# Stacks filled from SBUF in one step, values and logits in one product: the first stage of a two-layer kernel

**Profile.** One profiled execution on the slowest core, in us unless ns is written; L12 is line 12 of the kernel. 1 busy time (PEld: TensorE's weight loads), 2 busy tenths in 40 slices (PEclk: granted clock), 3 DMA queues, 4 the chain that ended last, 5 costly groups with the idle time before them and its releaser, 6 DMA issues.

```text
span 854.3 us, 14654 instructions
## 1 busy us (share of the span) xinstructions
PE 705.5 (83%) x5097; PEld 359.5 (42%) x5097; DVE 638.5 (75%) x1395; ACT 450.4 (53%) x922; POOL 197.2 (23%) x195
## 2 busy tenths in 40 slices
PE   4428788797987999979899899999886899899980
PEld 1116323231232234423444344445333456799880
DVE  7534899899898998997777878577643496888724
ACT  4110324360763877725175377687875356287751
POOL 7900000000000000007231040311101057367670
PEclk9655768695896999977699699799978799599996
DMA  6998310100101010000132031211202301144435
GB/s 154 154 215 161 80 45 1 45 1 11 33 7 53 2 54 3 3 1 2 40 79 60 25 77 39 58 45 33 57 2 99 99 31 49 57 60 69 61 32 151
DMA packets 58810, 47.98 MB, mean 56 GB/s; under 512 B 5745, under 2 KB 52465, under 8 KB 58257
## 3 DMA queue, kind: packets, MB, share of 16 engines
q1 hardware_dynamic: 47986, 37.31, 17.8%
q0 software_dynamic: 10752, 9.73, 7.7%
HBM read 27.89 MB, written 18.94 MB: 55 GB/s over the span
## 4 chain that ended last, share of the span: by engine, by line
PE 50%; DVE 22%; DMA 10%; ACT 6%; issue 6%; POOL 4%; SPq 2%; ACTq 0%; POOLq 0%; DVEq 0%
PE bank L1614 15%; PE bank L1599 12%; DVE part_max L1152 8%; PE bank L1580 5%; DMA acc_d<-arena,add_to 5%; ACT arena L961 3%; DMA k_d<-arena 3%; PE bank L1541 2%; PE bank L1531 2%; PE bank L1603 2%; POOL in_segment L856 2%; PE bank L1584 2%; PE bank L1713 1%; POOL acc_d L893 1%; PE bank L1565 1%
## 5 line engine op out<-in xcount | busy, mean ns | idle before, releaser
L961 ACT ACTIVATE arena<-bank 128x512 f32<-128x512 f32 (+3 forms) x640 | 295.7, 538 | 213.0 <-PE bank L1599 161.8
L1152 DVE TENSOR_REDUCE part_max<-bank 128x1 f32<-128x512 f32 (+3 forms) x640 | 353.6, 604 | 62.8 <-PE bank L1580 35.5
L1580 PE MATMUL bank<-k_stack,q_stack 60*128 60x512 bf16 (+3 forms) x640 | 201.3, 408 | 57.7 <-DVE part_max L1152 37.0
L1599 PE MATMUL bank<-q_stack,k_stack 60*128 60x512 bf16 (+3 forms) x640 | 170.2, 377 | 15.4 <-ACT arena L961 9.9
L1614 PE MATMUL bank<-arena,v_aug 128*32 128x512 f32 (+3 forms) x1280 | 157.1, 564 | 0.6
L1599 PEld LDWEIGHTS bank<-q_stack,k_stack 60*128 60x128 bf16 x640 | 44.9, 95 | 170.6 <-ACT arena L961 149.1
L1580 PEld LDWEIGHTS bank<-k_stack,q_stack 60*128 60x128 bf16 x640 | 53.4, 97 | 121.1 <-DVE part_max L1152 91.3
L856 POOL DMA_INDIRECT in_segment<-cand_at_d,row_of x16 | 15.3, 954 | 306.2 <-DVE segment_of L1244 301.7
L1584 PE MATMUL bank<-hide_q,ident_b 64*128 64x128 bf16 x512 | 70.9, 242 | 0.0
L893 POOL DMA_INDIRECT acc_d<-arena,add_to x39 | 60.7, 1556 | 36.8 <-ACT arena L1041 29.3
L873 POOL DMA_INDIRECT sums_d<-arena,token_of x16 | 25.5, 1592 | 149.4 <-DVE arena L1259 133.4
(11 more groups left out here) (262 smaller groups left out, 827.7 us busy)
## 6 DMA issues: line engine op xcount, KB each, us to landing
arena<-in_fc_dram SPq DMA_DIRECT2D x32, 256.0 KB, 2.8
q_stack<-q_d SPq DMA_DIRECT2D x8, 384.0 KB, 7.5
rows_d<-arena SPq DMA_DIRECT2D x3, 890.5 KB, 6.8
lay1b<-rows_d SPq DMA_DIRECT2D x13, 205.5 KB, 2.8
acc_d<-zeros SPq DMA_DIRECT2D x2, 1088.0 KB, 5.3
q_stack<-in_w_dram SPq DMA_DIRECT2D x1, 2048.0 KB, 9.2
arena<-acc_d SPq DMA_DIRECT2D x8, 256.0 KB, 4.9
q_d<-arena SPq DMA_DIRECT2D x4, 384.0 KB, 8.2
```

The lines of the kernel that those rows point to most:

```text
L961: act.activation(probsT[:, n % NP, lo:QC], bank[2 + n % 3][:, lo:QC], ACT.Exp).then_inc(probsT_ready, 1)
L1152: dve.reduce_max(part_max[:, k % 3, j % 2 * (G // 2) + j // 2, a, kc:kc + 1], bank[MAX_BANKS[n % 3]][:, 0:w], AX.X).then_inc(max_read, 1)
L1580: mm = pe.matmul(bank[MAX_BANKS[n % 3]][:, 0:w], q_stack[rows, c, slot, P * a:P * (a + 1)], k_stack[rows, g, QC * kc:QC * kc + w], start=T ...
L1599: mm = pe.matmul(bank[2 + n % 3][:, lo:QC], k_stack[rows, g, P * kt:P * (kt + 1)], q_stack[rows, c, slot, lo:QC], start=True, stop=True)
```

**Old kernel.**

| what | before |
|---|---|
| median of 3 executions | 861.05 us |
| lowest to highest | 853.79 to 862.04 us |
| the profiled execution: its own time | 856.12 us |
| the profiled execution: span of the trace | 854.3 us |
| mean granted TensorE clock | 0.835 |
| busy: TensorE / VectorE / ScalarE / GpSimd | 705.5 / 638.5 / 450.4 / 197.2 us |
| moved by transfers | 47.98 MB, 56 GB/s over the span |

**Reference program.**

```python
xn = layernorm(x)                                  # (2048, 128)
q, k, v = xn @ Wq + bq, xn @ Wk + bk, xn @ Wv + bv # 16, 4 and 4 heads of width 8
scores = q @ k.T / sqrt(8) + slope * (key - query), causal
s = softmax(scores) @ v @ Wo + bo
xr = xn / rms(xn) * norm_weight
logits = xr @ router_weight.T + router_bias        # (2048, 16)
probs = softmax(logits); idx = top_k(logits.T, 128)
y = gelu(xr[idx] @ fc1 + b1) @ fc2 + b2            # gated by probs, added up by token
x = x + s * silu(y_of_tokens)
# the second layer: a recurrence over time, and 8 experts with two of them for each token
```

**Modification.** The part buffers become three. A chunk's query parts go by twelve transfers of 64 KB from `q_part` straight into `q_stack` on SyncE's queue; the key parts go by six transfers of 24, 16 and 8 rows, twice, straight into `k_stack`, issued by ScalarE, for which the key weights are laid out three times, so that `k_part` holds 96 partitions. A chunk's stacks are full after these 18 transfers; the third buffer is used again by chunk 3 once chunk 0's are in. Values and logits of a token tile come from one product with 48 columns, made in the first stage for two chunks at a time, and their VectorE work and the exponential of the logits are in the first stage too, where they were side work of the main loop. The constant rows are issued by SyncE; `v_aug` is cleared before the statistics; the position rows come after the first normalisation. The zeros for `sums_d`, the table of the experts (behind them on GpSimd's queue), and the first expert weights start when all four stacks are in; the shared weights of layer two are loaded at the seventh `turn_max`.

```diff
-FIRST_COLS ... ("Wq", D), ("Wk", KVH * DH)
+FIRST_COLS ... ("Wq", D), ("Wk", 3 * KVH * DH)
-SIDE = ("v", "route", "turn_max", "turn_out", "routeT", ...)
+SIDE = ("turn_max", "turn_out", "routeT", ...)
-    early = [("v", c) for c in range(NCH)] + [("route", 0), ("probs", 0), ("routeT", 0)]
+    early = [("routeT", 0), ("probs", 0)]
+        PARTS_BUF = 3
+        PAIR_W = KD + E0
+        STACK_LOADS = 16 * 2 * (3 + PRODUCTS)
 # sync
+            sp.wait_ge(const_rows_ready, 1)
+            sp.dma_start(rows_d.rearrange("n (a b) -> a n b", a=TT), const_rows).then_inc(const_rows_out, 16)
...
+            sp.wait_ge(const_rows_out, 16)
+            for half in range(2):
+                sp.dma_start(k_stack[HALF * half:HALF * half + BIAS_ROWS, :, :],
+                             rows_d.unsqueeze(1).broadcast_to([BIAS_ROWS, KVH, T])).then_inc(const_in, 16)
             for c in range(NCH):
                 sp.wait_ge(parts_ready, c + 1)
-                first = 0
-                for n in (3, 2, 1):
...
-                sp.wait_ge(parts_out[c], 96)
                 for half in range(2):
...
+                    for p, a in enumerate((0, 1, 2, 0, 1, 0)):
+                        at = HALF * half + BIAS_ROWS + DH * p
+                        sp.dma_start(q_stack[at:at + DH, c, :, :], q_part[HALF * half:HALF * (half + 1), i, a, :]
+                                     ).then_inc(stack_in[c], 16)
+            for c in range(NCH):
+                sp.wait_ge(stack_in[c], STACK_LOADS)
...
 # gpsimd
+            for c in range(NCH):
+                pool.wait_ge(stack_in[c], STACK_LOADS)
             pool.dma_start(sums_d.rearrange("(a p) w -> p a w", p=P),
 # scalar, take_qk
-                    act.wait_ge(parts_out[c - 2], 96)
+                    act.wait_ge(parts_ready, c - 1)
+                if c >= PARTS_BUF:
+                    act.wait_ge(stack_in[c - PARTS_BUF], STACK_LOADS)
...
+            def load_k(c):
+                act.wait_ge(parts_ready, c + 1)
+                for half in range(2):
+                    at = HALF * half + BIAS_ROWS
+                    for b in range(3):
+                        rows = DH * (3 - b)
+                        act.dma_start(k_stack[at:at + rows, :, QC * c:QC * (c + 1)],
+                                      k_part[0:KD * (3 - b), c % PARTS_BUF, b, :]).then_inc(stack_in[c], 16)
+                        at += rows
...
             for c in range(NCH):
-                act.wait_ge(parts_out[c], 96)
+                act.wait_ge(stack_in[c], STACK_LOADS)
 # vector, first stage
             parts(0)
             dve.wait_ge(weights_in, 16)
+            normalise_chunk(2)
+            parts(1)
+            values_and_logits(0)
+            normalise_chunk(3)
+            parts(2)
+            parts(3)
+            values_and_logits(1)
 # tensor, first stage
+                if c % 2 == 1:
+                    pe.wait_ge(rwT_ready, 1)
+                    if c > 1:
+                        pe.wait_ge(values_logits_read, c // 2)
+                    for a in range(2 * TPC):
+                        t = TPC * (c - 1) + a
+                        mm = pe.matmul(bank[6][:, PAIR_W * a:PAIR_W * (a + 1)], xnT[:, P * t:P * (t + 1)], Wv_rwT,
+                                       start=True, stop=True)
+                    mm.then_inc(values_logits_ps, 1)
 # tensor, main loop
-                        pe.wait_ge(stack_in[c], 16 * 4)
+                        pe.wait_ge(stack_in[c], STACK_LOADS)
```

More of the change, by code:

```diff
@@ L62 @@
 MAX_BANKS = (0, 1, 7)
-SIDE = ("v", "route", "turn_max", "turn_out", "routeT", "token_of", "take", "hidden", "y", "attnT", "s0", "xn1")
+SIDE = ("turn_max", "turn_out", "routeT", "token_of", "take", "hidden", "y", "attnT", "s0", "xn1")
 def columns(*sizes):
@@ L189, in run @@
                 self.rows_in[n] = self.sync + 2.2
-            elif kind == "route":
-                self.logits = self.on_vector(0, 1.8)
             elif kind == "token_of":
@@ L326, in two_layers @@
         bank = [ctx.enter_context(nc.psum_tensor(f"bank{i}", [P, QC], F32)) for i in range(8)]
-        q_d = scratch("q_d", (NCH, PRODUCTS, D, QC), BF16)
-        k_d = scratch("k_d", (NCH, PRODUCTS, KVH * DH, QC), BF16)
         bias_d = scratch("bias_d", (NCH, BIAS_ROWS, H, QC), BF16)
@@ L355, in two_layers @@
         slopes, chunk_start = (first_w[0:NCH * H, FIRST_COLS[name]] for name in ("slope", "chunk_start"))
-        bk = first_w[0:KVH * DH, FIRST_COLS["bk"]]
-        rw_raw, nw_col, hid_bias, Wv, Wo, bo_rows, nw_rows, rb_rows, gw, gb_rows, decay, first = (
-            rest_w[:, REST_COLS[name]] for name in ("rwT", "nw_col", "hid_bias", "Wv", "Wo", "bo_rows", "nw_rows",
+        bk = first_w[0:3 * KVH * DH, FIRST_COLS["bk"]]
+        rwT, nw_col, hid_bias, Wo, bo_rows, nw_rows, rb_rows, gw, gb_rows, decay, first = (
+            rest_w[:, REST_COLS[name]] for name in ("rwT", "nw_col", "hid_bias", "Wo", "bo_rows", "nw_rows",
                                                     "rb_rows", "gw", "gb_rows", "decay", "first"))
@@ L363, in two_layers @@
         bqs = sb("bqs", [D, 1])
-        rwT = sb("rwT", [D, E0])
+        Wv_rwT = rest_w[:, REST_COLS["Wv"].start:REST_COLS["rwT"].stop]
         ident = sb("ident", [P, P])
@@ L421, in part @@
             return v if len(shape) == 1 else v.rearrange("p (a b) -> p a b", a=shape[0])
+        PARTS_BUF = 3
         q_f, q_rest = part(0, 2, QC), part(1024, 2, QC)
-        q_part = part(2048, 1536).bitcast(BF16).rearrange("p (i a t) -> p i a t", i=2, a=3)
+        q_part = part(2048, PARTS_BUF * 768).bitcast(BF16).rearrange("p (i a t) -> p i a t", i=PARTS_BUF, a=3)
         KD = KVH * DH
-        k_f, k_rest = part(3584, 2, QC)[0:KD], part(4608, 2, QC)[0:KD]
-        k_part = part(5632, 1536)[0:KD].bitcast(BF16).rearrange("p (i a t) -> p i a t", i=2, a=3)
+        k_f, k_rest = part(4352, 2, QC)[0:3 * KD], part(5376, 2, QC)[0:3 * KD]
+        k_part = part(6400, PARTS_BUF * 768)[0:3 * KD].bitcast(BF16).rearrange("p (i a t) -> p i a t", i=PARTS_BUF, a=3)
         NB = NCH * H
-        bias_rows = part(7168, 3072)[0:NB].bitcast(BF16).rearrange("p (r t) -> p r t", r=BIAS_ROWS)
-        positions_f, pos_f, pos_rest = (part(10240 + QC * i, QC)[0:NB] for i in range(3))
+        bias_rows = part(8704, 3072)[0:NB].bitcast(BF16).rearrange("p (r t) -> p r t", r=BIAS_ROWS)
+        positions_f, pos_f, pos_rest = (part(11776 + QC * i, QC)[0:NB] for i in range(3))
         x_route = part(14336, TT, D)
@@ L519, in two_layers @@
         parts_ready = sem("parts_ready")
-        parts_out = [sem(f"parts_out{c}") for c in range(NCH)]
+        values_logits_ps = sem("values_logits_ps")
+        values_logits_read = sem("values_logits_read")
         slope_parts = sem("slope_parts")
@@ L531, in two_layers @@
         probs_ready = sem("probs_ready")
+        const_rows_ready = sem("const_rows_ready")
         const_rows_out = sem("const_rows_out")
@@ L643, in _ @@
                              bias_d[:, :, hs, :].rearrange("c r s t -> r c (s t)")).then_inc(bias_in, 16)
+            sp.wait_ge(const_rows_out, 16)
+            for half in range(2):
+                sp.dma_start(k_stack[HALF * half:HALF * half + BIAS_ROWS, :, :],
+                             rows_d.unsqueeze(1).broadcast_to([BIAS_ROWS, KVH, T])).then_inc(const_in, 16)
             for c in range(NCH):
                 sp.wait_ge(parts_ready, c + 1)
-                first = 0
-                for n in (3, 2, 1):
[L649 to L655, removed]
-                sp.wait_ge(parts_out[c], 96)
-                for half in range(2):
[L658 to L665, removed]
+                i = c % PARTS_BUF
+                for half in range(2):
+                    for p, a in enumerate((0, 1, 2, 0, 1, 0)):
[4 more added lines that the diff above has]
+                sp.wait_ge(stack_in[c], STACK_LOADS)
             def clear_for_layer1(n):
@@ L702, in _ @@
                         clear_for_layer1(n - 1)
+                    elif n == 6:
+                        sp.dma_start(ws1, ws1_d).then_inc(shared_in, 16)
+                        sp.dma_start(ws2, ws2_d.rearrange("(a p) d -> p a d", p=P)).then_inc(shared_in, 16)
                 elif kind == "candidates":
@@ L778, in _ @@
             pool.memset(minus_half[:, :], -0.5)
+            link(pool.memset(v_aug[:, :, :, :], 0.0))
+            pool.memset(v_aug[:, :, :, DH:DH + 1], 1.0).then_inc(v_aug_cleared, 1)
             for n in range(NCH):
@@ L789, in _ @@
                         last = positions(const_rows[:, SLOPE_ROWS.start + 2 * a + 1, :], 1, 0)
-                    link(last)
-                    pool.dma_start(rows_d.rearrange("n (a b) -> a n b", a=TT), const_rows).then_inc(const_rows_out, 16)
+                    last.then_inc(const_rows_ready, 1)
                 elif n == 1:
@@ L802, in _ @@
                     pool.engine_nop().then_inc(consts_ready, 1)
[L803 to L808, removed]
             pool.wait_ge(rstd_ready, NCH)
@@ L913, in take_qk @@
```

(103 more changed lines are left out.)

16 lines of the change are left out of this document (6 added, 10 removed).

**Estimate beforehand.** The prediction took transfers to bound the first stage and VectorE the loop behind its start. An earlier loop start (23 us) plus side products (14) minus queueing (7) gave 30 us, carried to the end: 831 us, 817 to 846.

**Effect.** The edit cost 1.0% of the run time.

| | before | after |
|---|---|---|
| median of 5 executions | 861.05 us | 867.57 us |
| lowest to highest | 853.79 to 862.04 us | 860.25 to 869.80 us |
| ratio to before, 95% interval | | 1.0104 (1.0058 to 1.0150) |
| the profiled execution: its own time, span | 856.12, 854.3 us | 869.80, 868.1 us |
| busy TensorE / VectorE / ScalarE / GpSimd | 705.5 / 638.5 / 450.4 / 197.2 us | 709.3 / 631.6 / 451.5 / 196.0 us |

What follows compares the result with a forecast made beforehand.

Steps and rivals of the forecast that it cites:

- lead of the first stage: Time gained before the main loop and carried to the end: 23 + 14 - 7 is 30 us.
- 24 us at 199 GB/s: First stage: time to move four chunks' queries and keys, 4.7 MB, straight into the stacks.
- the stacks are then full near 50 us: First stage: with transfers starting from 19.5 us, all four chunks' stacks are filled near 50 us.
- 19 to 29 us: SyncE in the first stage: forty-eight issues at 0.39 to 0.6 us each, beside the transfers.
- let the last q and k through near 30 us: First stage: chunk 0's stacks, full near 30 us, free the last q and k; loop starts near 36 us, 23 us earlier.
- A wait that the sum had only right before the first exp: Before the first exp, ScalarE and SyncE wait for all stacks; named in the slower case, with full stacks at 86 us.
- The 14 us of side products fall into idle time: Value products and logits, 14.4 us of TensorE between 59.4 and 93.2 us, move into idle time of the first stage.
- The lead lasts: Behind the loop's start VectorE is the limit, 187 of 207 us, so the 30 us gained is carried to the end.
- The way to a slower kernel that the prediction named: Stack transfers at 16.5 us a chunk: stacks full at 86 us, first exp near 100 us, about 868 us; slower, chance 0.04.
- About 7 us: Subtracted once stacks are in: zeros, table and expert weights start together, with the first six maximum rows queued behind them.

**Why the prediction was wrong.**

Forecast were 831 us (817 to 846); measured were 867.57 us, 1.0104 of before. Two things made the kernel slower than forecast: the stack transfers ran at half the assumed rate, which, with a wait that holds up the loop, used up the whole lead of the first stage (the first exp product came at 94.3 us, before the change at 93.2 us), and the main loop's list, which the change sorted anew, costs some 13 us that the prediction did not have.

- **The failed step: "24 us at 199 GB/s", and so "the stacks are then full near 50 us".** This is the term for moving 4.7 MB of q and k parts into the stacks. The rate was read from a stretch of before with other transfers in it. The new ones ran at 102 to 119 GB/s, the 48 issues took 45.3 us instead of 19 to 29 us, and the stacks were full at 74.9 us. Chunk 0's, which were to let the last q and k through near 30 us, were full at 45.4 us. So the loop started at 48 us and not at 36 us, did little until 75 us, and its first exp product came at 94.3 us. With the same bytes sent by 8 transfers to 48 rows each, instead of 48 transfers to 8 rows (the rows are one part's, read eight times, so the scores are not the kernel's), the stacks were full at 59.3 us and the kernel took 854.1 instead of 866.9 us in one round on one chip.
- **A wait that the sum had only right before the first exp.** Stacks full near 50 us and a lead of 30 us, so a first exp near 63 us, leave 13 us between the two; it took 19.5 us. ScalarE waits for all stacks ahead of its whole list, so the turned logits, VectorE's search over them and the maxima behind it stand still as well. With that wait moved to ScalarE's first exp it took 12.1 us.
- **What sets that rate** is shown in part. With transfers to 8 rows the transfer engines were busy for 0.57 to 0.75 of the time; with 16 rows each they were full, and moved 125 to 131 GB/s; with 48 rows, full as well, 162 to 163 GB/s. The number of issues is not shown to set it: 48 issues of 16 rows and half the columns, and 24 of 16 rows, both kept the engines full, at 119 to 120 and 125 to 131 GB/s, and 8 issues of 48 rows still took SyncE 28.6 us. Width and number changed together in the last of these, and so did the rows that were read, so the share of each stays open. The Trainium skill, DMA: Bandwidth & Descriptors, "Why a DMA increments its semaphore by 16 and not by 1", says that a transfer is split over the largest number of engines up to 16 that divides the outermost dimension of both sides: 8 for 8 rows. The trace agrees. The page of the changed kernel's profile shows for the queue of ScalarE's 24 key transfers:

```profile
q10 hardware_dynamic: 1824, 1.57, 1.0%
```

  8 x (96 + 64 + 32) = 1536 of these 1824 packets are data of 1 KB, and the 288 left are 8 x (12 + 16 + 8), which fits one for each engine that 24, 16 and 8 rows allow. The Trainium skill, SBUF — State Buffer, "Door 1: The DMA port swizzle", says that a transfer's bandwidth depends on how many of SBUF's 16 ports its partitions reach; the growth of the rate from 8 to 16 to 48 rows goes that way, but no run here isolates a port.
- **"The 14 us of side products fall into idle time" held, and was worth nothing by itself here.** They run at 20.7 and 36.5 us while the transfers go on. The first exp waits for the stacks, not for TensorE.
- **"The lead lasts" was right for a lead of 13 us.** With the query rows sent to 48 rows at a time the first exp came 13 us earlier, and the end 12.4 and 12.8 us earlier, with either list. For smaller leads it is not shown: moving only ScalarE's wait took 7 us out of the way to the first exp and gave no clear fall of the median (1.0117 of before, the changed kernel 1.0104 and 1.0110).
- **What was missed: the list.** Moving values and logits out of the loop changes the input of the model that sorts it. With the list of before put back and nothing else changed, the kernel took 854.0 us against 866.9 us in one round (0.9986 and 1.0110 of before). From the 384th exp unit to the 512th and from there to the last the loop took 4.5 and 2.7 us longer, and a loss of that order repeats in four traces with the new list against four with the old; in the second of these stretches the mean clock is 0.88 against 0.93, because it falls to 0.50 early in the stretch in all four with the new list and in none with the old. Why the order does that was not tested. The list alone is the distance between the changed kernel and the one before: with the old list the two are equal within 0.5%.
- **The way to a slower kernel that the prediction named,** transfers at the old pace of 16.5 us a chunk, first exp near 100 us and 868 us, had the right mechanism. The pace was (74.9 - 20.6) / 4 = 13.6 us and the first exp came at 94.3 us, 1.1 us later than before, which would have made some 862 us; that 868 us was met is chance, since the cost of the list, which is not in that sum, made up the difference. It was given too little weight, a chance of 0.04.
- **"About 7 us" for what starts together when the stacks are in** had no working behind it, and was too large in the changed kernel. From the maxima's split to the first exp it is 87.1 to 94.3 us, 7.2 us, mostly six issues on SyncE; but before the change the same way took 6.4 us (86.8 to 93.2 us), so what was added is 0.8 us. Where the list of before lets VectorE reach that split sooner, GpSimd's two products for the experts' table, which now start with the stacks, hold it up by another 7 us: 3.99 and 3.72 us for two small steps that take 0.23 and 0.29 us otherwise.

**What to carry to other kernels.**

A rate read from a stretch belongs to the shapes of that stretch: before a trip through HBM is replaced by many transfers inside SBUF, count the destination rows of each, since fewer bytes in narrow transfers can take as long as more bytes in wide ones. A wait for "all of it" ahead of an in-order list holds back steps that need none of it. Where a model in the program orders the work, time a change with the old order as well, or a change of the stage and a change of the order are measured as one.

**What the runs showed of the hardware that was not expected.**

- Equal bytes in equal 1 KB packets from SBUF to SBUF: 102 to 119 GB/s with query transfers into 8 rows each, 125 to 131 with 16, 162 to 163 with 48; the keys' transfers into 8, 16 and 24 rows ran beside them each time.
- In the run whose score products have 20 rows instead of 60, with the columns and instructions the same, the granted clock stayed at 0.50 (1.2 GHz) from 69 to 700 us, although TensorE was busy for 99.0 of the first 108.0 us and for 294.9 of the 300 us from 400 us on. Over the whole kernel it was 0.617, against 0.822 to 0.864 in the profiled executions with 60 rows, and the time was 1174.75 us. Whether the rows do it, or the values that are left out with them, was not tested.
- With the same products in another order the granted clock of one stretch was 0.87 to 0.88 in four traces, and 0.93 to 0.94 in four with the other order.
- A VectorE cast of 16 x 128 elements took 3.99 us and a subtraction 3.72 us while GpSimd multiplied 128 x 2048 elements, against 0.23 and 0.29 us. The Trainium skill, SBUF — State Buffer, "Who interferes with whom", says that such pairs exclude each other for a whole instruction. The trace agrees: with each chunk's queries sent to 48 rows at a time and the list of before, both steps end with GpSimd's products, which ran from 61.29 us for 4.17 us and from 65.54 us for 3.61 us.
